# The second edge layer of a four-layer graph network: message sums by a forward scan of turned rows in place of carried one-hot products

## The edit

Before, a group's sums came from eight products and four copies of a carry. After, TensorE only turns the four weighted tiles of `M` (features on the partitions, the group's 504 rows along the free axis), and one VectorE scan, state = f x state + message, replaces the copy of `psA` to `AT`. Its factor `f` is 0 where a new destination begins and 1 elsewhere. It starts from the last column of the group before it. The factors are a new DRAM tensor `f5` of 200 x 126, written in the first phase. Each group loads its four rows of it, spread over 128 partitions, into one of four buffers `fr`. The halo row of `M` keeps message zero. In the first layer the halo entry of `dinv` goes from 1 to 0, and one memset and two small stores are added to the preparation.

```diff
-    fm = sb("fm", [HT, 2, EPT])
+    f5 = sb("f5", [HT, 2, RW])
...
-        pool.memset(dinv[:, :, 0:1], 1.0).then_inc(s_mem, 1)
+        pool.memset(dinv[:, :, 0:1], 0.0).then_inc(s_mem, 1)
+        pool.memset(f5[:, :, 0:1], 1.0).then_inc(s_mem, 1)
...
-            sp.dma_start(half(T["fm"], b), fm[:, b, :]).then_inc(s_rows, 16)
+            sp.dma_start(half(T["fm"], b), f5[:, b, 1:RW]).then_inc(s_rows, 16)
+            sp.dma_start(half(T["f5"], b), f5[:, b, :]).then_inc(s_rows, 16)
...
-        dve.tensor_scalar(fm[:, :, :], fl[:, :, :], -1.0, 1.0, ALU.mult, ALU.add)
+        dve.tensor_scalar(f5[:, :, 1:RW], fl[:, :, :], -1.0, 1.0, ALU.mult, ALU.add)
...
+    fr = [sb(f"fr{i}", [128, W4]) for i in range(4)]
+    AT = [sb(f"at{i}", [128, W4]) for i in range(2)]
...
+        def mask(g, s):
+            if there(g, NGE):
+                if not before(g, 4):
+                    gate(kp, sp, s_at, g - 3)
+                sp.dma_start(fr[s][:, :].rearrange("p (k j) -> p k j", k=GT),
+                             T["f5"][bass.ds(g * GT, GT), :].partition_broadcast(128)).then_inc(s_fr[s], 16)
...
             load(t - 2, (u - 2) % 4)
+            mask(t, u)
...
                 if not before(g3, 2):
                     dve.wait_ge(s_y, g3 - 1)
-                dve.tensor_copy(AT[r3][:, :, :], psA[r3][:, 0:W4].rearrange("p (q e) -> p q e", q=GT)).then_inc(s_at, 1)
+                s3 = (u - 3) % 4
+                dve.wait_ge(s_fr[s3], landed(g3, s3, 4))
+                if not before(g3, 1):
+                    dve.wait_ge(s_at, g3)
+                init = 0.0 if before(g3, 1) else AT[1 - r3][:, W4 - 1:W4]
+                dve.tensor_tensor_scan(AT[r3][:, :], fr[s3][:, :], psA[r3][:, 0:W4], init, ALU.mult, ALU.add).then_inc(s_at, 1)
...
-        def carry(g, s, q):
...
-            act.wait_ge(s_co, g * GT + q)
-            o = 128 * ((q + GT - 1) % GT)
-            act.activation(M[s][0:1, q, :], psC[0:1, o:o + 128], ACT.Copy).then_inc(s_ci, 1)
...
-        def sums(g, s, q):
...
-            pe.wait_ge(s_ci, g * GT + q + 1)
-            s0 = kp.select(g, q)
-            pe.matmul(psC[0:RW, 128 * q:128 * (q + 1)], s0, M[s][:, q, :], start=True, stop=True).then_inc(s_co, 1)
-            ins = pe.matmul(psA[r][:, q * RW:(q + 1) * RW], M[s][:, q, :], s0, start=True, stop=True)
-            if q == GT - 1:
+        def turn(g, s):
+            if there(g, NGE):
+                r = s % 2
+                pe.wait_ge(s_m, g + 1)
+                if not before(g, 2):
+                    pe.wait_ge(s_at, g - 1)
+                for q in range(GT):
+                    ins = pe.transpose(psA[r][:, q * RW:(q + 1) * RW], M[s][:, q, :], kp.ident[0:RW, 0:RW])
                 ins.then_inc(s_a, 1)
```

More of the change, by code:

```diff
@@ L333, in _ @@
         pool.memset(rb[:, :, EPT:RW], 0.0).then_inc(s_mem, 1)
-        pool.wait_ge(s_mem, 18)
+        pool.wait_ge(s_mem, 19)
         pool.affine_select(out=kp.ident[:, :], in_=kp.ident[:, :], compare_op=ALU.not_equal, fill=1.0,
@@ L370, in _ @@
         for b in range(2):
-            sp.dma_start(half(T["fm"], b), fm[:, b, :]).then_inc(s_rows, 16)
+            sp.dma_start(half(T["fm"], b), f5[:, b, 1:RW]).then_inc(s_rows, 16)
+            sp.dma_start(half(T["f5"], b), f5[:, b, :]).then_inc(s_rows, 16)
             sp.dma_start(half(T["bm"], b), bm[:, b, :]).then_inc(s_rows, 16)
-        sp.wait_ge(s_rows, 96)
+        sp.wait_ge(s_rows, 128)
     @block.vector
@@ L385, in _ @@
         dve.wait_ge(s_ld, 160)
-        dve.wait_ge(s_mem, 18)
+        dve.wait_ge(s_mem, 19)
         dve.wait_ge(s_iota, 2)
@@ L1105, in phase_second @@
     M = [sb(f"m{i}", [RW, GT, 128]) for i in range(4)]
-    AT = [sb(f"at{i}", [128, GT, RW]) for i in range(2)]
+    fr = [sb(f"fr{i}", [128, W4]) for i in range(4)]
+    AT = [sb(f"at{i}", [128, W4]) for i in range(2)]
     Hr = [sb(f"hr{i}", [RW, GT, 128]) for i in range(2)]
@@ L1109, in phase_second @@
     G = [sb(f"g{i}", [RW, GT, GW]) for i in range(4)]
-    psC = m.ps("carry", [128, 512])
     psA = [m.ps(f"agg{i}", [128, 512]) for i in range(2)]
@@ L1118, in phase_second @@
     s_h, s_m = sem("rows"), sem("messages")
-    s_ci, s_co, s_a, s_at, s_y = sem("carry_in"), sem("carry_out"), sem("summed"), sem("sum_out"), sem("product")
+    s_fr, s_a, s_at, s_y = m.ring("mask_loaded", 4), sem("turned_messages"), sem("summed"), sem("product")
     s_x2, s_hr, s_t2, s_h2, s_g, s_ge, s_sa = (sem("x2"), sem("own_rows"), sem("turned"), sem("turned_out"),
@@ L1241, in row @@
                 ins.then_inc((s_h, s_hr)[w], 1)
-        def carry(g, s, q):
[L1244 to L1250, removed]
-            act.wait_ge(s_co, g * GT + q)
-            o = 128 * ((q + GT - 1) % GT)
-            act.activation(M[s][0:1, q, :], psC[0:1, o:o + 128], ACT.Copy).then_inc(s_ci, 1)
         def body(t, u):
             rb = (u - 1) % 2
-            g3, s3 = t - 3, (u - 3) % 4
-            carry(g3, s3, 0)
             pl, ph = halves(t - 1)
@@ L1270, in body @@
                                psG[0:RW, :].rearrange("p (b w) -> p b w", b=2)[:, :, 0:2 * GW], ACT.Copy).then_inc(s_ge, 1)
-            carry(g3, s3, 1)
             g5, s5, r5 = t - 5, (u - 5) % 4, (u - 5) % 2
@@ L1276, in body @@
             for q in range(GT):
-                if q == 2:
-                    carry(g3, s3, 2)
                 if there(g5, NGE):
@@ L1282, in body @@
                     row(rb, 1, Hr[r5], Xp[s5], q)
-            carry(g3, s3, 3)
             g6, r6 = t - 6, u % 2
@@ L1317, in body @@
             g7, r7 = t - 7, (u - 7) % 2
-            sums(g3, s3, 0)
+            turn(g3, s3)
             if there(g6, NGE):
@@ L1330, in body @@
                           start=True, stop=False, skip_group_check=True)
-            sums(g3, s3, 1)
             if there(g4, NGE):
@@ L1334, in body @@
                 for q in range(GT):
-                    ins = pe.matmul(psY[r4][0:RW, q * 128:(q + 1) * 128], AT[r4][:, q, :], kp.w1t[:, :],
+                    ins = pe.matmul(psY[r4][0:RW, q * 128:(q + 1) * 128], AT[r4][:, q * RW:(q + 1) * RW], kp.w1t[:, :],
                                     start=False, stop=True, skip_group_check=True)
                 ins.then_inc(s_y, 1)
-            sums(g3, s3, 2)
             if there(g7, NGE):
@@ L1346, in body @@
                 ins.then_inc(s_g, 1)
-            sums(g3, s3, 3)
         straight(NGE, 8, body)
@@ L2566, in gnn_kernel @@
         ("R", (N, 2)), ("X1", (ROWS, D)), ("X2", (ROWS, D)), ("G", (SLOTS, GW)), ("X3", (ROWS, D)),
-        ("GE", (SLOTS, D)), ("dr", (NT, RW)), ("fm", (NT, EPT)), ("bm", (NT, RW)), ("XD", (NX * GT * RW, D)), ("XB", (NT, D)), ("B8", (NT, SW)))}
+        ("GE", (SLOTS, D)), ("dr", (NT, RW)), ("fm", (NT, EPT)), ("f5", (NT, RW)), ("bm", (NT, RW)), ("XD", (NX * GT * RW, D)), ("XB", (NT, D)), ("B8", (NT, SW)))}
     with ExitStack() as whole:
```

## The computation

```python
h = jnp.maximum(_layernorm(x, axis=-1), 0.0)
# L1: edge_weight is (25000,), W is (128, 128)
msgs = edge_weight[:, None] * h[src]
agg = jax.ops.segment_sum(msgs, dst, num_segments=50000)
x = x + agg @ W.T + b
```

## Baseline

| what | before |
|---|---|
| time, median of 3 | 3285.55 us (3269.69 to 3292.98) |
| profiled execution | 3291.74 us |
| its span | 3290.2 us |
| PE busy in the span | 2180.5 us (66%) |
| DVE busy in the span | 2056.8 us (63%) |
| ACT busy in the span | 1831.9 us (56%) |
| POOL busy in the span | 1463.1 us (44%) |
| instructions that touch `M` of the second layer | 1165.0 to 1541.8 us |

### One profiled run, no edit

How to read it: one execution, slowest core, us unless ns; L and a number is a source line. 1 busy time by engine, 2 the same in 40 slices (tenths; PEclk the granted TensorE clock), 3 DMA queues, 4 the chain that set the end, 5 groups by cost and what they waited for, 6 DMA issues and landing times. The chain is left out here.

```text
span 3290.2 us, 51305 instructions
## 1 busy us (share of the span) xinstructions
PE 2180.5 (66%) x10415; PEld 1486.2 (45%) x10415; DVE 2056.8 (63%) x8546; ACT 1831.9 (56%) x4530; POOL 1463.1 (44%) x1444
## 2 busy tenths in 40 slices
PE   2345555555655657777577675985666489898896
PEld 0124434443433446666566673443333255455553
DVE  4565655555655646665656557876888567666664
ACT  1456665666665647676567662437999334333332
POOL 7345555555655365552545430000000266666663
PEclk8777777777777869999677787998999799999998
DMA  3134444444444435555444443427999533333331
GB/s 80 35 93 133 136 128 133 131 129 136 138 135 129 127 89 149 137 141 137 115 126 139 129 111 101 132 82 235 309 309 306 174 87 87 89 91 93 94 100 37
DMA packets 465464, 432.85 MB, mean 132 GB/s; under 512 B 57639, under 2 KB 361814, under 8 KB 465300
## 3 DMA queue, kind: packets, MB, share of 16 engines
q1 hardware_dynamic: 398868, 356.73, 36.2%
q0 software_dynamic: 64192, 74.09, 8.9%
q10 hardware_dynamic: 2240, 0.01, 0.0%
HBM read 249.96 MB, written 184.53 MB: 132 GB/s over the span
## 5 line engine op out<-in xcount | busy, mean ns | idle before, releaser
L2349 POOL DMA_INDIRECT out_dram<-mlp_ou,mlp_iro x200 | 223.0, 1115 | 196.8 <-issue 195.9
L1055 PE MATMUL first_ps_carry<-first_m,k_S 126*126 126x128 f32 x400 | 105.5, 353 | 304.9 <-issue 269.6
L497 POOL DMA_INDIRECT second_xs<-t_X,second_irs x200 | 204.0, 1020 | 190.0 <-ACT second_m L1238 89.2
L497 POOL DMA_INDIRECT a_xd<-in_x_dram,a_ird x152 | 167.1, 1099 | 266.4 <-DVE first_xo L910 224.6
L497 POOL DMA_INDIRECT project_xs<-t_X,project_irs x200 | 200.7, 1003 | 182.1 <-ACT project_he L1554 120.7
L2331 POOL DMA_INDIRECT mlp_bx<-t_X,k_bslot x2 | 2.0, 1016 | 609.0 <-POOLq L2596 608.7
L1055 PEld LDWEIGHTS first_ps_carry<-first_m,k_S 126*126 126x126 f32 x400 | 78.8, 236 | 400.5 <-issue 400.2
L497 POOL DMA_INDIRECT first_rd<-t_R,a_irs x200 | 201.1, 1006 | 130.6 <-POOLq L2596 70.0
L928 ACT ACTIVATE first_m<-first_ps_carry 1x128 f32<-1x128 f32 x199 | 50.8, 255 | 339.9 <-remote 336.4
L2342 POOL DMA_INDIRECT mlp_xs<-t_X,mlp_irs x200 | 207.3, 1037 | 64.1 <-issue 58.0
L497 POOL DMA_INDIRECT a_xs<-in_x_dram,a_irs x200 | 201.7, 1009 | 74.0 <-issue 60.5
(11 more groups left out here) (401 smaller groups left out, 6871.6 us busy)
## 6 DMA issues: line engine op xcount, KB each, us to landing
t_X<-first_x SPq DMA_DIRECT2D x194, 256.0 KB, 2.1
first_x<-in_x_dram SPq DMA_DIRECT2D x97, 256.0 KB
project_x<-t_X SPq DMA_DIRECT2D x97, 256.0 KB
x_x<-t_X SPq DMA_DIRECT2D x97, 256.0 KB, 4.4
t_X<-x_x SPq DMA_DIRECT2D x97, 256.0 KB
out_dram<-x_ou SPq DMA_DIRECT2D x97, 256.0 KB, 4.8
t_G<-second_g SPq DMA_DIRECT2D x50, 267.8 KB
t_X<-first_xo SPq DMA_DIRECT2D x50, 252.0 KB
```

The source lines that it names most:

```text
L497: pool.indirect_dma_start(dst[:, q, :], None, table, bass.IndirectOffsetOnAxis(ap=idx[:, q:q + 1], axis=0)).then_inc(s_rows, 16)
L1055: pe.matmul(psC[0:RW, 128 * q:128 * (q + 1)], s0, M[r][:, q, :], start=True, stop=True).then_inc(e_co, 1)
L2349: pool.indirect_dma_start(out, bass.IndirectOffsetOnAxis(ap=iro[s][:, q:q + 1], axis=0), OU[s][:, q, :], None, bounds_check=N - 1, oob_is_ ...
```

## Forecast, written ahead of the run

The carry was taken to set 7.3 us a group before, and three limits near 5.3 us after, giving 5.8; 1.5 us x 50 = 75 us, less about 1 for preparation and 4 for ramps: 3285.5 - 70 = 3215 us, range 3188 to 3252.

## On the chip

New time over old: 0.9949, so faster.

| what | before | after |
|---|---|---|
| time, median of 38 runs each | 3289.71 us | 3273.08 us |
| ratio after/before | | 0.9949 (95% interval 0.9929 to 0.9968) |
| profiled execution, its span | 3291.74, 3290.2 us | 3274.70, 3273.2 us |
| second layer, first instruction to the first of the next stage | 407.5 us | 388.3 us |
| third layer's projection, same bounds | 412.4 us | 401.9 us |

The kernel became 17 us faster, 0.5%, where 70 us were forecast. The second layer gave 19 us. The other stages went up and down by up to 11 us, with code that the change does not touch. In the eleven profiles of this study, the projection took 392 to 413 us and the fourth layer 694 to 724 us, with code that no run changed there, so differences of this size come by themselves.

What follows compares the result with a forecast made beforehand.

Steps and rivals of the forecast that it cites:

- GpSimd's floor: Middle of the second edge layer: GpSimd was taken to need at least 5.2 us a group, (168.1 + 44.2)/41.
- two others of 5.3 us: Second layer, per group: VectorE's work at 5.3 us, and ScalarE's loop with VectorE (factors, eight rows, weighting) estimated at 5.3.
- their meshing: Second layer: three limits near 5.3 us would not mesh perfectly, one reason given for expecting 5.8 us a group.
- What sets the pace is the carry: Second layer: the carry between TensorE and ScalarE, four times a group, was said to set the 7.3 us a group.
- The forecast had 1.5 us: Saving expected per group of the second layer, from 7.3 to 5.8 us, counted over 50 groups as 75 us.
- GpSimd waited 89 us for rows: Second layer's middle, 300 us before the change: GpSimd waited 89.2 us for rows to be freed, behind the carry.
- 5.8 us a group: Second layer's expected group time after the change, allowing for imperfect meshing and a 258 KB load more per group.
- The strongest way to the other side: Second layer: fewer products lower TensorE's clock, stretching the rest, and gathers land late; 7.5 us a group, about 3297 us.
- The added loads: Second layer: each group brings a 258 KB load more to transfer engines already busy 0.53 of the time.

## Review

### Why the prediction was wrong

**Main cause.** With four gathers of 126 rows in a group, as before the change, the second layer does not run faster than about 7.1 us a group. Four versions of the changed kernel with all gathers and the same lead (as it is, without the added loads of the scan's factors, with other loads in their place, with a plain copy in place of the scan) ran at 7.09 to 7.20 us a group. With three gathers and all else the same it ran at 5.43 us, with two at 5.45 us, and the layer took 314 and 312 us in place of 388 us. The shorter groups that the change makes possible did come, at 5.2 to 5.8 us, but after a few of them VectorE sat idle, in ten cases for 3 to 10 us, until a product was reported that TensorE's record shows as long finished. Such idle time before the addition to the state rows was 56 us in 300, or 1.3 us a group, and with three gathers it is gone.

**The step that failed** is "GpSimd's floor is (168.1 + 44.2)/41 = 5.2 us". It added the time in which GpSimd issues a gather (1.03 us) and the gap behind it, and took four such times as all that the gathers can cost a group, one limit beside two others of 5.3 us, with 0.5 us for their meshing. The runs show that the fourth gather costs 1.8 us a group (5.43 to 7.20 us). It does not cost this in GpSimd or in the transfers: at the start of the layer 28 gathers went through at 1.30 us each, and in its middle VectorE never waited for a gathered row. Most of it shows up where VectorE waits for TensorE's results, which reach it late (1.3 us a group). By what path four gathers bring that about is open. The Trainium skill says in "Perfetto Trace Analysis", section "Summary: the profiler window per engine type", that for a DMA issued by GpSimd the record ends when its descriptors are made, and the moving of the data is hidden. This trace agrees: a gather's record takes 1.0 us, and in the middle of the layer its last data arrive 2.2 to 5.5 us after its start. But that hidden time is not what was paid for here.

**"What sets the pace is the carry"** was half true. With half its gathers and the carry untouched, the kernel before already fell from 7.36 to 6.27 us a group. So the carry by itself allows 6.3 us, not 7.3 us, and taking it away is worth 0.8 us a group where the gathers allow it (6.27 to 5.45 us, 42 us in the layer). The forecast had 1.5 us. Part of what looked like the carry's cost was lateness: 45 carry copies in 250 us of the kernel before began 0.9 us (median) after the recorded end of a product that ended among gathers, and five others after 0.04 us. That GpSimd waited 89 us for rows was read as room to spare, but what the gathers cost stood in the waits of other engines.

**What was right.** The scan was put at 1.26 us and took 1.23 us. The four turns were to cost under 1 us and took 0.7 us. VectorE was put at 5.3 us a group and is busy 5.1 us (235.8/46) in groups of 5.43 us with three gathers, where it is the limit. So 5.8 us a group would have been met, had four gathers not held the layer. TensorE was put at 3.5 us a group. It took 3.8 us with three gathers (173.5/46) and 4.7 us in the changed kernel (196.9/42), at the lower clock.

**The added loads** of the scan's factors were feared for the transfer engines. Without them the pace was 7.09 us in place of 7.20 us, and with them added to the kernel before the time was 1.0014 of it (0.9966 to 1.0061). They cost 0.1 to 0.3 us a group, less than the times can resolve.

**The strongest way to the other side**, TensorE's clock, followed and did not lead. The granted clock fell to 0.82 of full speed (a mix of 2.4 and 1.2 GHz), but in the run with three gathers, with the same products, it was 0.99. In a wait of VectorE from 1356.6 to 1362.9 us the granted clock was full until 1361.4 us, and half from there to 1371.7 us, so the lower clock came after most of the wait.

**What stays open.** It is shown that the number of gathers in a group sets the pace, and that neither the added loads, nor the transfer engines' share, nor a GpSimd that is busy 0.78 of the time with pauses does. It is not shown by what path four gathers delay a product of TensorE, or whether the product or only its signal is late. Nor is it shown whether what counts is the gathers themselves or that GpSimd has no pause left: four of them need 5.2 us of a group that could take 5.4. Three gathers and one fill of the same length, without a pause, would tell. The run with a shorter lead does not, since there the statistics waited 54 us in 300 for gathered rows instead. In both kernels about half of the late products end 0.9 to 1.8 us after GpSimd's last gather of a run, which is a hint and no more.

### What to carry to other kernels

The issue time of an indirect transfer need not be its price, even where its data come in time. Before counting on a group time near the sum of its gathers' issue times, drop one gather in an experiment and see whether the group shortens by more than that gather's issue. When several unlike changes (less work on one engine, fewer loads) all leave the mean time of a step the same and only move the waits about, look for a shared limit in what none of them touched. When a run is to rule out a cause, look at what its engines waited for, too: a new wait of the same length can hide that the old one is gone. And take the mean over many steps, not the short ones: here the median step said 5.7 us and the mean 7.2 us.

### What the hardware showed that was not expected

A product can be reported to its consumer long after its recorded end: 6.2 us in one case that was followed through the trace, 9.7 us at most in the changed kernel, and 2.5 us at most before the same addition in the kernel before. With three or two gathers in a group the largest was 0.8 us. In the profile it stands as an idle time with the releaser "remote". A fourth gather in a group, issued in 1.3 us, cost the group 1.8 us, though 28 gathers in a row went through at 1.30 us each, and plain loads beside them pushed the transfer engines to 0.83 busy without harm.
